# One projection instead of two for the rotary rotation, and a higher share for identity matmuls in planned waits

## The diff under test

The weights `wq_rot` and `wk_rot` and their biases are no longer loaded or projected. The query matmuls have 256 columns instead of 512, those of keys and values 32 instead of 48 per tile. VectorE reads the swapped columns from the one projection: the product with the sine is two operations on groups of four columns instead of one on all 16, and GpSimd adds only the 8 turned columns. The lengths of these jobs in the plan are changed, and `WARM` goes from 0.62 to 0.85, for both programs.

```diff
-WARM = 0.62
+WARM = 0.85
...
-        p.job("project", "PE", ("query", c), 2600, ...
-        p.job("rope", "DVE", ("from", "query", c), 700, ...
-        p.job("project", "PE", ("key", c), 2000, ...
+        p.job("project", "PE", ("query", c), 1450, ...
+        p.job("rope", "DVE", ("from", "query", c), 650, ...
+        p.job("project", "PE", ("key", c), 1850, ...
...
-        p.job("parts", "POOL", ("sum_q", c), 700, [("from", "query", c)], port=True)
-        p.job("parts", "POOL", ("sum_k", c), 350, [("from", "key", c)], port=True)
+        p.job("parts", "POOL", ("sum_q", c), 400, [("from", "query", c)], port=True)
+        p.job("parts", "POOL", ("sum_k", c), 230, [("from", "key", c)], port=True)
...
-        self.wq, self.bq = sb("wq", [P, DC, 2 * D]), sb("bq", [1, 2 * D])
+        self.wq, self.bq = sb("wq", [P, DC, D]), sb("bq", [1, D])
...
-        self.loads = 13
+        self.loads = 9
...
-                    nc.tensor.matmul(out[:], weights.one[:], weights.bq[:], start=True, stop=False)
+                    nc.tensor.matmul(out[:, 0:D], weights.one[:], weights.bq[:], start=True, stop=False)
...
-                            last = nc.tensor.matmul(out[own_rows, :], xn_t[:, k, t * P:t * P + OWN_TILE], weights.wq[:, k, :],
+                            last = nc.tensor.matmul(out[own_rows, 0:D], xn_t[:, k, t * P:t * P + OWN_TILE], weights.wq[:, k, :],
...
-                            last = nc.tensor.matmul(out[:, t * 48:(t + 1) * 48], xn_t[:, k, t * P:(t + 1) * P], weights.wkv[:, k, :],
+                            last = nc.tensor.matmul(out[:, t * 2 * dim:(t + 1) * 2 * dim], xn_t[:, k, t * P:(t + 1) * P], weights.wkv[:, k, :],
...
-                            nc.gpsimd.tensor_tensor(whole[:], whole[:], rest[:], ALU.add).then_inc(q_step[c], 1)
+                            turned = slice(0, dim // 2)
+                            nc.gpsimd.tensor_tensor(by_head(whole)[:, :, turned], by_head(whole)[:, :, turned], by_head(rest)[:, :, turned], ALU.add).then_inc(q_step[c], 1)
...
+                def rotated(whole, rest):
+                    quarter = dim // 4
+                    return ((whole, slice(0, dim), slice(0, dim), slice(0, dim)),
+                            (rest, slice(0, quarter), slice(quarter, 2 * quarter), slice(dim, dim + quarter)),
+                            (rest, slice(quarter, 2 * quarter), slice(0, quarter), slice(dim + quarter, dim + 2 * quarter)))
...
-                    for dst, at, table in ((q_whole[c % 2], 0, slice(0, dim)), (q_rest[c % 2], D, slice(dim, 2 * dim))):
+                    for dst, to, at, table in rotated(q_whole[c % 2][:].rearrange("p (h d) -> p h d", d=dim), q_rest[c % 2][:].rearrange("p (h d) -> p h d", d=dim)):
...
-                    nc.vector.tensor_tensor(k_whole[c % 2][:], src[:, :, 0:dim], tables[:, own_part, 0:dim], ALU.mult)
-                    nc.vector.tensor_tensor(k_rest[c % 2][:], src[:, :, dim:2 * dim], tables[:, own_part, dim:2 * dim], ALU.mult)
-                    nc.vector.tensor_copy(stacks.v[:, own_part, 0:dim], src[:, :, 2 * dim:48]).then_inc(slot_read, 1)
+                    for dst, to, at, table in rotated(k_whole[c % 2][:], k_rest[c % 2][:]):
+                        nc.vector.tensor_tensor(dst[:, :, to], src[:, :, at], tables[:, own_part, table], ALU.mult)
+                    nc.vector.tensor_copy(stacks.v[:, own_part, 0:dim], src[:, :, dim:2 * dim]).then_inc(slot_read, 1)
```

More of the change, by code:

```diff
@@ L473, in project @@
     def project(c):
-        p.job("project", "PE", ("query", c), 2600, [("from", "turn_x", c, DC - 1)], holds=True, early=True)
-        p.job("rope", "DVE", ("from", "query", c), 700, [("query", c), ("own_tables",)] + earlier("last_q", c - 2), frees=("query", c))
-        p.job("project", "PE", ("key", c), 2000, [("from", "turn_x", c, DC - 1)], holds=True, early=True)
+        p.job("project", "PE", ("query", c), 1450, [("from", "turn_x", c, DC - 1)], holds=True, early=True)
+        p.job("rope", "DVE", ("from", "query", c), 650, [("query", c), ("own_tables",)] + earlier("last_q", c - 2), frees=("query", c))
+        p.job("project", "PE", ("key", c), 1850, [("from", "turn_x", c, DC - 1)], holds=True, early=True)
         p.job("rope", "DVE", ("from", "key", c), 450, [("key", c)] + earlier("last_k", c - 2), frees=("key", c))
-        p.job("parts", "POOL", ("sum_q", c), 700, [("from", "query", c)], port=True)
-        p.job("parts", "POOL", ("sum_k", c), 350, [("from", "key", c)], port=True)
+        p.job("parts", "POOL", ("sum_q", c), 400, [("from", "query", c)], port=True)
+        p.job("parts", "POOL", ("sum_k", c), 230, [("from", "key", c)], port=True)
         p.job("parts", "ACT", ("first_q", c), 750, [("sum_q", c)] + earlier("turn_q", c - 2, GH - 1))
@@ L696, in __init__ @@
         self.nc, self.stacks, self.sources = nc, stacks, sources
-        self.wq, self.bq = sb("wq", [P, DC, 2 * D]), sb("bq", [1, 2 * D])
-        self.wkv, self.bkv = sb("wkv", [P, DC, 48]), sb("bkv", [1, CHUNK_TILES, 48])
+        self.wq, self.bq = sb("wq", [P, DC, D]), sb("bq", [1, D])
+        self.wkv, self.bkv = sb("wkv", [P, DC, 2 * ROTARY.dim]), sb("bkv", [1, CHUNK_TILES, 2 * ROTARY.dim])
         self.one = sb("one", [1, P])
@@ L719, in load @@
         dim = ROTARY.dim
-        for n, (w, b) in enumerate(((wq, bq), (wq_rot, bq_rot))):
+        for n, (w, b) in enumerate(((wq, bq),)):
             sp.dma_start(self.wq[:, :, n * D:(n + 1) * D], w.rearrange("(c p) n -> p c n", p=P)).then_inc(self.loaded, 16)
             sp.dma_start(self.bq[:, n * D:(n + 1) * D], b.unsqueeze(0)).then_inc(self.loaded, 16)
-        for n, (w, b) in enumerate(((wk, bk), (wk_rot, bk_rot), (wv, bv))):
+        for n, (w, b) in enumerate(((wk, bk), (wv, bv))):
             sp.dma_start(self.wkv[:, :, n * dim:(n + 1) * dim], w.rearrange("(c p) n -> p c n", p=P)).then_inc(self.loaded, 16)
@@ L1623, in key @@
                     out = free_slot(op)
-                    nc.tensor.matmul(out[:, 0:tiles * 48], weights.one[:], weights.bkv[:].rearrange("o t n -> o (t n)"), start=True, stop=False)
+                    nc.tensor.matmul(out[:, 0:tiles * 2 * dim], weights.one[:], weights.bkv[:].rearrange("o t n -> o (t n)"), start=True, stop=False)
                     wait_freed(pe, ("turn_x", c, DC - 1))
@@ L1961, in _ @@
                             wait_freed(pool, ("key", c))
-                            nc.gpsimd.tensor_tensor(whole[:], whole[:], rest[:], ALU.add).then_inc(k_step[c], 1)
+                            turned = slice(0, dim // 2)
+                            nc.gpsimd.tensor_tensor(whole[:, :, turned], whole[:, :, turned], rest[:, :, turned], ALU.add).then_inc(k_step[c], 1)
                         elif op[0] == "rest_k":
@@ L2029, in rope_q @@
                         dve.wait_ge(q_step[c - 2], 5)
-                    for dst, at, table in ((q_whole[c % 2], 0, slice(0, dim)), (q_rest[c % 2], D, slice(dim, 2 * dim))):
-                        last = nc.vector.tensor_tensor(dst[:].rearrange("p (h d) -> p h d", d=dim),
-                                                       src[:, at:at + D].rearrange("p (h d) -> p h d", d=dim),
-                                                       own_tables[:, c, table].unsqueeze(1).to_broadcast([P, att.heads, dim]), ALU.mult)
+                    for dst, to, at, table in rotated(q_whole[c % 2][:].rearrange("p (h d) -> p h d", d=dim), q_rest[c % 2][:].rearrange("p (h d) -> p h d", d=dim)):
+                        last = nc.vector.tensor_tensor(dst[:, :, to], src[:, 0:D].rearrange("p (h d) -> p h d", d=dim)[:, :, at],
+                                                       own_tables[:, c, table].unsqueeze(1).to_broadcast([P, att.heads, at.stop - at.start]), ALU.mult)
                     last.then_inc(slot_read, 1)
                 def rope_k(c):
-                    src = slot(("key", c))[:, 0:tiles * 48].rearrange("p (t n) -> p t n", n=48)
+                    src = slot(("key", c))[:, 0:tiles * 2 * dim].rearrange("p (t n) -> p t n", n=2 * dim)
                     wait_filled(dve, ("key", c))
```

## The computation

```python
def apply_rope(x):                                   # x: ..., 2048, 16
    half = D // 2                                    # 8
    theta = 10000.0 ** (-jnp.arange(half) / half)
    freqs = pos[:, None] * theta[None, :]
    cos, sin = (jnp.cos(freqs), jnp.sin(freqs))
    x1 = x[..., :half]
    q = half // 2
    rot = jnp.concatenate([-x1[..., q:], x1[..., :q]], axis=-1)
    x_rot = x1 * cos + rot * sin
    return jnp.concatenate([x_rot, x[..., half:]], axis=-1)

q = (x @ Wq + bq).reshape(B, T, 16, 16).transpose(0, 2, 1, 3)
k, v = x @ Wk + bk, x @ Wv + bv                      # one head of 16 for all
q, k = apply_rope(q), apply_rope(k)
out = softmax(causal(q @ k.T / 4)) @ v
```

## Baseline

| | before |
|---|---|
| time, median of 3 runs (lowest to highest) | 748.59 us (729.66 to 749.51) |
| the profiled execution, slowest core | 728.49 us, span 726.7 us |
| spans of the eight cores | 715.6 to 726.7 us |
| mean granted TensorE clock, share of full speed | 0.976 to 0.995 |
| busy share of the span: TensorE, VectorE, ScalarE, GpSimd | 95%, 75%, 52%, 40% |
| identity matmuls, first program / second program | 46 / 74 |
| 440 to 450 us: TensorE / VectorE busy | 10.00 / 9.32 us |
| 450 to 500 us: TensorE / VectorE busy | 49.25 / 45.03 us |

### One profiled run, no edit

One profiled execution on the slowest core, in us unless ns is written; L12 is line 12 of the kernel. 1 busy time (PEld: TensorE's weight loads), 2 busy tenths in 40 slices (PEclk: granted clock), 3 DMA queues, 4 the chain that ended last, 5 costly groups with the idle time before them and its releaser, 6 DMA issues.

```text
span 726.7 us, 13429 instructions; the slowest of 8 cores (715.6 to 726.7 us)
## 1 busy us (share of the span) xinstructions
PE 689.8 (95%) x4220; PEld 398.5 (55%) x4220; DVE 547.6 (75%) x1360; ACT 374.5 (52%) x781; POOL 291.2 (40%) x343
## 2 busy tenths in 40 slices
PE   8998999999999999999899989999979998999987
PEld 4555555544454454544677777877634233345675
DVE  2367899989999887710299999997898997754583
ACT  3342445624546465598244454547314654777731
POOL 5231028555746687789534444444221000001131
PEclk9898799999999999999999999999989999999999
DMA  8591040031000000000030000000010000000000
GB/s 241 130 223 52 1 104 18 2 80 38 4 1 17 3 2 16 2 16 1 9 77 4 2 1 1 0 2 1 1 30 1 1 2 1 1 1 3 1 16 14
DMA packets 20189, 20.37 MB, mean 28 GB/s; under 512 B 7034, under 2 KB 15228, under 8 KB 20092
## 3 DMA queue, kind: packets, MB, share of 16 engines
q1 hardware_dynamic: 18876, 17.17, 9.6%
q0 software_dynamic: 768, 1.57, 0.9%
q10 hardware_dynamic: 480, 0.79, 0.5%
HBM read 10.24 MB, written 0.59 MB: 15 GB/s over the span
## 4 chain that ended last, share of the span: by engine, by line
PE 37%; DVE 8%; issue 3%; ACT 2%; POOL 1%; DMA 0%; POOLq 0%; ACTq 0%; SPq 0%; DVEq 0%
PE rotary_ps_slot L1745 6%; PE rotary_ps_out L1706 4%; PE rotary_ps_scores L1688 4%; PE rotary_ps_slot L1662 4%; PE rotary_ps_scores L1745 3%; PE rotary_ps_slot L1762 3%; PE rotary_ps_scores L1762 2%; DVE rotary_piece_max L2055 2%; PE rotary_ps_slot L1721 1%; DVE rotary_h_work L2128 1%; PE rotary_ps_slot L1725 1%; DVE rotary_ps_slot L2057 1%; PE rotary_ps_scores L1721 1%; PE rotary_ps_slot L1754 1%; ACT rotary_probs L1817 1%
## 5 line engine op out<-in xcount | busy, mean ns | idle before, releaser
L1210 ACT ACTIVATE latent_probs<-latent_ps_scores 128x512 f32<-128x512 f32 (+1 forms) x320 | 150.6, 540 | 116.1 <-PE latent_ps_scores L1070 61.1
L1295 POOL TENSOR_TENSOR latent_both<-latent_probs 128x512 f32<-128x512 f32 (+2 forms) x144 | 156.5, 1112 | 76.4 <-ACT latent_probs L1210 50.4
L1355 DVE TENSOR_REDUCE latent_piece_max<-latent_ps_slot 128x1 f32<-128x512 f32 x192 | 119.8, 681 | 14.7 <-PE latent_ps_slot L1024 14.3
L1024 PE MATMUL latent_ps_slot<-latent_k_stack,latent_q_stack 96*128 96x512 f32 (+3 forms) x320 | 123.2, 431 | 3.9 <-DVE latent_piece_max L1355 2.9
L1070 PE MATMUL latent_ps_scores<-latent_q_stack,latent_k_stack 98*128 98x512 f32 (+1 forms) x320 | 111.9, 400 | 0.1
L1817 ACT ACTIVATE rotary_probs<-rotary_ps_scores 128x512 f32<-128x512 f32 (+3 forms) x160 | 73.5, 546 | 40.5 <-PE rotary_ps_scores L1688 25.9
L1024 PEld LDWEIGHTS latent_ps_slot<-latent_k_stack,latent_q_stack 96*128 96x128 f32 x320 | 58.4, 195 | 50.5 <-DVE latent_piece_max L1355 25.8
L1070 PEld LDWEIGHTS latent_ps_scores<-latent_q_stack,latent_k_stack 98*128 98x128 f32 x320 | 61.1, 195 | 30.4 <-ACT latent_probs L1210 18.2
L1094 PE MATMUL latent_ps_out<-latent_probs,latent_v_tiles 128*32 128x512 f32 (+3 forms) x640 | 68.4, 545 | 0.5 <-ACT latent_probs L1210 0.5
L1359 DVE CUSTOM_DVE_ANT_0 latent_ps_slot<-latent_ps_slot,future_q 128x128 f32<-128x128 f32 (+3 forms) x128 | 59.6, 516 | 9.3 <-PE latent_ps_slot L1024 9.0
L2055 DVE TENSOR_REDUCE rotary_piece_max<-rotary_ps_slot 128x1 f32<-128x512 f32 x96 | 59.0, 679 | 4.3 <-PE rotary_ps_slot L1662 4.2
(11 more groups left out here) (261 smaller groups left out, 1209.1 us busy)
## 6 DMA issues: line engine op xcount, KB each, us to landing
latent_q_stack<-w_gate_up_T_high SPq DMA_DIRECT2D x28, 128.0 KB, 2.5
x_tok<-in_x SPq DMA_DIRECT2D x4, 512.0 KB, 9.8
latent_q_stack<-w_gate_up_T_low SPq DMA_DIRECT2D x14, 128.0 KB, 2.4
latent_inverse_all<-latent_inverse SPq DMA_DIRECT2D x28, 64.0 KB, 2.2
latent_k_stack<-latent_k_part POOLq DMA_DIRECT2D x24, 64.0 KB, 2.7
raw_gu<-in_w_gu SPq DMA_DIRECT2D x1, 1408.0 KB, 9.3
latent_probs<-in_wqT_a SPq DMA_DIRECT2D x1, 1024.0 KB, 9.2
latent_probs<-in_wo_a SPq DMA_DIRECT2D x1, 1024.0 KB, 9.9
```

Source lines behind the costliest of these rows:

```text
L1024: nc.tensor.matmul(out[:, 0:w], stacks.q[0:MROW, u % att.ring, row * P:(row + 1) * P], stacks.k[0:MROW, g % att.kv_groups, c * CH:c * CH + ...
L1210: nc.scalar.activation(probs[:, s % att.probs_slots, bank, off:], ps_s[number % SCORE_BANKS][:, off:], ACT.Exp, scale=att.scale).then_inc( ...
L1295: nc.gpsimd.tensor_tensor(both[:, a % SUM_BUFFERS, bank, off:], probs[:, 2 * pair % att.probs_slots, bank, off:], probs[:, (2 * pair + 1) ...
L1355: nc.vector.reduce_max(piece_max[:, u, row, c:c + 1], scored, AX_X).then_inc(slot_read, 1)
```

## Timing with the edit

The kernel needs nearly the same time, 0.35% less.

| | before | after |
|---|---|---|
| time, median of 20 runs each (lowest to highest) | 730.79 us (728.10 to 750.71) | 727.74 us (724.83 to 744.65) |
| ratio | | 0.9965, interval 0.9951 to 0.9979 |
| profiled execution, slowest core | 728.49 us | 727.86 us |
| spans of the eight cores in it | 715.6 to 726.7 us | 714.6 to 725.7 us |

It is a gain of 0.35%, some 2.5 us of 729, where 4.5 of 728.5 us were forecast.

What follows compares the result with a forecast made beforehand. TensorE was taken to bound the kernel where the change acts. From the profiled 728.5 us, -5 for the rotation, +1 for a changed order and -1 for the planned waits gave about 724 us, range 713 to 743 us.

Steps and rivals of the forecast that it cites:

- The forecast of the direction: Whole kernel: faster, about 724 us from 728.5; chances 0.15 faster by over 2%, 0.79 within 2%, 0.06 slower by over 2%.
- the rotation: Query and key projections without the rotated weights: -5 us in the sum, counted from 6.5 us saved on TensorE.
- The work that the narrower projections save: TensorE's projections: query chunks halved, 5.8 us for four; key biases 0.7 us for four; key products unchanged; 6.5 us.
- What of it reaches the end: Of the 6.5 us saved in the projections 5 count, as VectorE, busy 9.32 of 10 us, may keep part.
- The changed order: Order of work in the kernel: +1 us, given without further argument.
- The higher share: 40 to 100 more identity matmuls: 3 to 6 us of clock back against 2 to 5 us in the way, net -1 us.
- The way to a slower kernel: A hundred more identity matmuls before ready work, 22 us, less 6 for the rotation: 744 us; over 2% slower, chance 0.06.

## Looking back

### Why the prediction missed

The main cause of the small gain: in the order of instructions that the change's new job lengths give, TensorE loses clock. The same code with the old lengths in the plan, hence the old order, took 0.9907 of the time before; the change took 0.9965. So 0.58%, some 4 us of 729, went into the order. At equal clock (the span that each kernel has at a mean clock of 0.980, on the straight line through the clock and span of every core) the orders differ by 1 us at most (720.4 us in the old and 721.2 in the new, 724.2 for the kernel before), so it is the clock and not the order's own waiting that costs.

The largest loss that the profiled execution shows is near 490 us: TensorE waits 0.65 and 1.56 us for PSUM buffers, and behind that its clock was halved for 13.65 us on four of eight cores. From the first attention's output projection to the end these four took 370.3 to 370.6 us and the other four 364.3 to 366.0; in the old order all eight took 364.0 to 365.1. That the waits let the clock fall there is shown by filling them (below). That they are all that the order costs is not: with ten identity matmuls put into them the kernel took 0.9951, which the interval (0.9921 to 0.9981) does not tell from the change's 0.9965.

The forecast of the direction held, and 727.74 us lay in the range of 713 to 743, but the forecast gain of 4.5 us was nearly twice the measured 2.5. The sum was -5 us for the rotation, +1 for a changed order of work, -1 for the identity matmuls. It counted the clock only as something that the identity matmuls give back; what the narrower projections and the new order could lose of it was put at nothing, without a reason. The terms, one by one:

- **The work that the narrower projections save** was estimated at 6.5 us: 5.8 for the queries, 0.7 for the key biases. At full clock a query chunk went from 2.90 to 1.62 us, which is 5.1 us for four, and the key products stayed at 1.90 us, as forecast; a key bias went from 0.52 to some 0.4 us. So 5.5 us, and the term was 18% too large: half the columns brought the bias to 59% and the products to 54%, not to half.
- **What of it reaches the end** was put at 5 us, with TensorE as the engine that paces. With nothing changed but the rotation's matmuls and products, in the old order and with the old share, the kernel took 0.9961, 2.8 us less; with the share at 0.85 in both it took 0.9907 against 0.9958, 3.7 us. At equal clock it is 4 to 5 us, so TensorE does pace most of it. What the sum left out is the clock: with the old share and order the narrower projections alone brought stretches of half clock, of 3.4 to 6.8 us, on five of eight cores during the third chunk's projections, although TensorE shows no wait there; why is open. Where the clock stayed, 3 us of the some 4.2 that three chunks save had been gained by the first score products. VectorE was busy 4.9 of 5 us in front of the third chunk and had no less to do; that it kept the rest is argued from its busy time, and no run took VectorE's work away.
- **The changed order** was put at +1 us, without a reason. With the old share the rotation in the new order took 1.0029 and in the old order 0.9961: the order cost 5.0 us. This is the step that failed most. With ten identity matmuls in the two waits near 490 us, which delayed nothing (the next transposition started at 487.31 us instead of 487.33), the clock fell there on none of the eight cores, and the part of the kernel from the first attention's output projection to the end went from 367.9 to 365.1 us on their mean. With the old share the same ten brought the kernel from 1.0029 to 0.9986, so 0.43 of the 0.68% are these waits (half clock of up to 13.65 us on seven cores became half clock of up to 6.8 us on three); part of the loss moved to later places, where the time at half clock rose from 9.4 to 11.9 us a core.
- **The higher share** was put at -1 us, as 3 to 6 us of clock less 2 to 5 us of matmuls in the way. The count held (52 more, 40 to 100 forecast) and so did the clock, but hardly any stood in the way. Alone, in the kernel before, the share gave 0.9958, 3.1 us; in the new order it gave 0.9965 against 1.0029, 4.7 us. At equal clock the kernel before took 724.2 us without it and 724.3 with it, and the rotation 1 us more with it than without (720.4 and 719.3). Its gain is in the first attention, which took 354.0 to 355.4 us in four kernels with the old share and 349.9 to 351.6 in four with the new one (at half clock 19.2 us a core before and 11.1 with the share alone), and, in the new order, also behind 490 us.
- **The way to a slower kernel** was seen in the wrong place: matmuls of the identity in front of ready work, 744 us. A slower kernel was indeed near, but by too few of them: with the share put back and all else as changed, the kernel is 0.3% slower than before.

So the terms -5, +1 and -1 us were really -2.8, +5.0 and -4.7 us (-0.39%, +0.68%, -0.64%), with a sum of -2.5. (Taken with the share raised ahead of the order, the rotation is -2.8, the share -3.9 and the order +4.2 us.) That the misses of the second and third, 4 us each, nearly cancelled was luck; that of the first stayed.

The Trainium skill, "TensorE: Matmul & The Clock Gate", "A second HAM failure mode: psum-queue depth-cycling", says that TensorE's short idle gaps between groups of matmuls, where PSUM buffers are cycled, make the clock swing between its two levels, though a single matmul at full clock takes no longer. The traces here agree near 490 us: 0.65 and 1.56 us of waiting for PSUM buffers, then a clock of 0.50 (1.2 GHz) on four cores for 13.65 us, in which a query chunk took 3.02 us, against 1.62 at full clock. The falls of the narrower projections in the old order came without such a gap.

The Trainium skill, "Perfetto Trace Analysis", "Identifying the Most-Contended Engine", says that the busy share of matmuls is no good measure of how close TensorE is to its limit, while VectorE's occupancy is a fair one. The traces go the same way: TensorE was shown busy for 10.00 of the 10 us from 440 us, and yet 5.5 us less of its work returned 2.8, and 4 to 5 at equal clock; how much of the difference is VectorE's no run shows.

### What to carry to other kernels

When a change takes work from TensorE or reorders it, look for the waits that this leaves, and look at the clock also where no wait shows: read the granted clock core by core, since the slowest of eight cores sets the time, and a core that kept its clock shows what the change is worth without the fall (364.3 to 366.0 us against 370.3 to 370.6 here, from the first attention's output projection on). Where job lengths feed a planner, time the new work in the old order and the new order apart: here correcting the lengths cost 4 to 5 us, more than the 3 to 4 that the narrower matmuls gave. Matmuls without use were free in a wait that was really there and in a PSUM buffer that was already free; put them in front of the wait for the buffer, not behind it, for the one that the planner had put into the 1.56 us wait started only after it.

### What the runs showed of the hardware that was not expected

Identical work does not give an identical clock: with the same 1.08 us of matmuls in the same hole near 490 us of the change, the clock fell to 0.50 on core 7 for 13.65 us and stayed at 1.00 on core 6, and in the first attention a fall at 64 to 66 us came on six of eight cores of the kernel before and not on the other two. Nor does a fall need a wait: with the rotation alone, in the old order, the clock of five cores fell after 8 us in which TensorE shows no wait. Over the runs of a kernel, 0.01 of a core's mean clock goes with 5 to 7 us of its span, which is as much as the whole rotation was worth.
